# One block for three stages: engine programs strung together, third row shifts and second keys at other places in SyncE's order, lead units one head earlier

## What was changed

The block of each stage goes; each stage function now returns its five engine programs, and one block runs them in order. Four places in the order of work go with it.

- The lead units stand in heads 19 to 30, and no longer in heads 20 to 31. TensorE's loop therefore has 9 rounds and not 10.
- The row shifts of the third group are spread by SyncE at the start of `attend`'s program, and no longer after the last stores of `project`.
- The load of the second keys stands in `project`, behind the stores of heads 18 and 19, and no longer at the start of `attend`.
- The queries of the fourth group are loaded with the first three, in `project`.

```diff
@@ first loads @@
-FIRST_LOADS = 2 + UPFRONT
+FIRST_LOADS = 2 + QRING
@@ project @@
-        LEADS_AT = HEADS - UPFRONT * UNITS
+        LEADS_AT = HEADS - 1 - UPFRONT * UNITS
...
-            return h - LEADS_AT if h >= LEADS_AT else None
+            return h - LEADS_AT if 0 <= h - LEADS_AT < UPFRONT * UNITS else None
...
-        block = stack.enter_context(nc.Block())
-
-        @block.gpsimd
-        def _(pool):
+        def pool_program(pool):
@@ project, SyncE @@
-                sp.wait_ge(q_st[par], 16 * (UPFRONT + 1))
+                sp.wait_ge(q_st[par], 16 * (QRING + 1))
...
             for t in range(5, HEADS // 2):
                 store_queries(t)
-                g = (unit(2 * t + 1) or 0) // UNITS
-                if unit(2 * t + 1) == UNITS * g + UNITS - 1:
-                    spread_of(sp, sh, r_scr, g)
+                if t == (KEYS_AT + KSTEPS) // 2:
+                    sp.wait_ge(sh.k_lo, KSTEPS)
+                    sp.dma_start(sh.kraw, k_scr[0, 1]).then_inc(sh.k_ld, 16)
+                for g in range(LEAD):
+                    if 2 * t + 1 == LEADS_AT + UNITS * (g + 1):
+                        spread_of(sp, sh, r_scr, g)
@@ project, TensorE @@
-            for h in range(LEADS_AT, HEADS):
+            for h in range(LEADS_AT // 2 * 2, HEADS):
                 pe.wait_ge(wq_lo, h + 3)
                 for half in range(2):
                     q_half(h // 2, h % 2, half)
-                    lead_piece(nc, pe, sh, sa, unit(h), half)
+                    if unit(h) is not None:
+                        lead_piece(nc, pe, sh, sa, unit(h), half)
+        return pool_program, sp_program, act_program, dve_program, pe_program
@@ attend, SyncE @@
-            load_k(1)
+            spread_of(sp, sh, r_scr, LEAD)
             for par in range(2):
                 sp.wait_ge(sh.q_st[par], 16 * (HEADS // 2 + 1))
-            load_q(3)
@@ cross_attention_ffn @@
+        with nc.Block() as block:
...
+            @block.tensor
+            def _(pe):
+                for programs in stages:
+                    programs[4](pe)
```

More of the change, by code:

```diff
@@ L89, in __init__ @@
         self.q_ld = [sem(f"q_loaded{p}") for p in range(QRING)]
+        self.k_ld = sem("k_loaded")
         self.k_first, self.v_ld = sem("first_k_loaded"), sem("v_loaded")
@@ L414, in _, with sp_program @@
                     load_wq(t, par)
-        @block.sync
-        def _(sp):
+        def sp_program(sp):
             def load_wk(g):
@@ L490, in _, with act_program @@
                 store_queries(t)
-                g = (unit(2 * t + 1) or 0) // UNITS
-                if unit(2 * t + 1) == UNITS * g + UNITS - 1:
-                    spread_of(sp, sh, r_scr, g)
-        @block.scalar
-        def _(act):
+                if t == (KEYS_AT + KSTEPS) // 2:
[4 more added lines that the diff above has]
+                        spread_of(sp, sh, r_scr, g)
+        def act_program(act):
             act.sem_inc(h_hi, H_B)
@@ L602, in _, with dve_program @@
                     values_hi(nc, sh, 0, v_part(h))
-        @block.vector
-        def _(dve):
+        def dve_program(dve):
             dve.sem_inc(h_lo, H_B)
@@ L780, in _, with pe_program @@
                         shifts_of(nc, dve, sh, unit(h) // UNITS)
-        @block.tensor
-        def _(pe):
+        def pe_program(pe):
             pe.sem_inc(xt_done, KC)
@@ L892, in attend @@
         oacc = stack.enter_context(nc.psum_tensor("out_acc", [P, 2, 512], F32))
-        k_ld, v_ld = sem("k_loaded"), sh.v_ld
+        k_ld, v_ld = sh.k_ld, sh.v_ld
         q_ld = sh.q_ld
@@ L1657, in cross_attention_ffn, with _ @@
         sh = Shared(nc, stack, sem)
-        project(nc, sem, sh, x, ctx_t, wq, wk, wv, k_scr, v_scr, q_scr, r_scr, m_scr, w_scr)
+        stages = [project(nc, sem, sh, x, ctx_t, wq, wk, wv, k_scr, v_scr, q_scr, r_scr, m_scr, w_scr)]
         entry = Entry(nc, stack)
-        attend(nc, sem, sh, entry, wo, k_scr, v_scr, q_scr, o_scr, r_scr)
-        output(nc, sem, sh, entry, x, wo, wgt, wut, wdt, (inv_g, inv_u, inv_i, s_wg, s_wu, s_wd), o_scr, out)
+        stages.append(attend(nc, sem, sh, entry, wo, k_scr, v_scr, q_scr, o_scr, r_scr))
+        stages.append(output(nc, sem, sh, entry, x, wo, wgt, wut, wdt, (inv_g, inv_u, inv_i, s_wg, s_wu, s_wd), o_scr, out))
+        with nc.Block() as block:
+            @block.gpsimd
+            def _(pool):
+                for programs in stages:
+                    programs[0](pool)
+            @block.sync
+            def _(sp):
+                for programs in stages:
+                    programs[1](sp)
+            @block.scalar
+            def _(act):
+                for programs in stages:
+                    programs[2](act)
+            @block.vector
+            def _(dve):
+                for programs in stages:
+                    programs[3](dve)
+            @block.tensor
+            def _(pe):
+                for programs in stages:
+                    programs[4](pe)
 _INS = ["x", "ctx_4096", "L0_xattn_Wq", "L0_xattn_Wk", "L0_xattn_Wv", "L0_xattn_Wo", "L0_ffn_w_gate", "L0_ffn_w_up", "L0_ffn_w_down",
```

## The computation

```python
# x: (4, 256, 512), ctx: (4, 1601, 512); layernorm over the last axis, no affine part
h = layernorm(x)
kv_in = concatenate([ctx, h], axis=1)                     # 1857 rows
q = (h @ Wq).reshape(4, 256, 4, 8, 128)                   # 32 heads
k = (kv_in @ Wk).reshape(4, 1857, 4, 128)                 # 4 key/value heads
v = (kv_in @ Wv).reshape(4, 1857, 4, 128)
scores = einsum('bqhgd,bkhd->bhgqk', q, k) / sqrt(128)
attn = softmax(scores)
x = x + einsum('bhgqk,bkhd->bqhgd', attn, v).reshape(4, 256, 4096) @ Wo
# then x = x + ffn(layernorm(x)): int8-style quantised gate, up and down products, inner size 256
```

## Where the time went without the edit

| what | value |
| --- | --- |
| median of 3 runs | 2320.02 us (2319.81 to 2324.64) |
| the profiled execution | 2325.28 us, its span 2323.3 us |
| TensorE matmul busy | 2235.4 us, 96% of the span |
| VectorE, ScalarE, GpSimd busy | 1817.7, 1543.6, 1189.8 us |
| scores (line 1022) on TensorE | first 551.1 us, last 2043.6 us |
| output products (line 1632) on TensorE | first at 2062.3 us |

### One profiled run, no edit

The page is one execution under the profiler, slowest core; times in us unless marked ns, Lnnn a source line. Parts: engine busy times, 40 slices in busy tenths (PEclk is TensorE's granted clock), DMA queues, the critical chain, the costliest instruction groups (busy, mean ns, idle before and its releaser), DMA issues. The chain is left out here.

```text
span 2323.3 us, 49625 instructions
## 1 busy us (share of the span) xinstructions
PE 2235.4 (96%) x18768; PEld 1629.6 (70%) x18768; DVE 1817.7 (78%) x2806; ACT 1543.6 (66%) x2751; POOL 1189.8 (51%) x1070
## 2 busy tenths in 40 slices
PE   8999999996999999999999999999999999988995
PEld 6888878873666666666666666666666676776774
DVE  4454434564999999999999999999999999756776
ACT  4333223424888888888888888888888888853231
POOL 1000001113777777777777777777777777841000
PEclk9999999997999999999999999999999999999997
DMA  7554336452222222221223222222122222255330
GB/s 258 156 184 153 121 104 187 151 112 90 45 45 59 62 58 46 53 67 49 55 45 75 45 59 45 74 47 59 45 72 49 59 45 44 54 158 158 92 97 29
DMA packets 330748, 197.87 MB, mean 85 GB/s; under 512 B 180580, under 2 KB 293380, under 8 KB 330532
## 3 DMA queue, kind: packets, MB, share of 16 engines
q1 hardware_dynamic: 320004, 157.59, 26.0%
q0 software_dynamic: 10528, 37.37, 5.7%
HBM read 128.68 MB, written 66.22 MB: 84 GB/s over the span
## 5 line engine op out<-in xcount | busy, mean ns | idle before, releaser
L951 POOL TENSOR_TENSOR probs_t<-probs,probs_t 128x512 f16<-128x512 f32 (+1 forms) x960 | 1105.5, 1159 | 423.2 <-ACT probs_t L1077 404.6
L1068 ACT ACTIVATE probs<-scores_below,score_scales 128x512 f32<-128x512 f32 (+1 forms) x960 | 686.3, 715 | 215.3 <-DVE scores_below L1135 208.3
L1022 PE MATMUL scores_t<-queries_pair,keys_pair 128*128 128x512 f16 (+1 forms) x2880 | 783.7, 382 | 27.7 <-PEq L264 14.1
L1040 PE MATMUL out_acc<-values_hi,probs_t 128*128 128x129 f16 (+1 forms) x7680 | 808.1, 220 | 1.2 <-POOL probs_t L951 1.2
L1040 PEld LDWEIGHTS out_acc<-values_hi,probs_t 128*128 128x128 f16 (+1 forms) x7680 | 623.9, 97 | 112.6 <-POOL probs_t L951 1.5
L1040 PE MATMUL out_acc<-values_lo,probs_t 128*128 128x128 f16 (+1 forms) x3840 | 701.5, 218 | 0.0
L1135 DVE TENSOR_TENSOR scores_below<-scores_t,row_shifts_all 128x512 f32<-128x512 f32 (+1 forms) x960 | 644.4, 675 | 57.5 <-PE scores_t L1022 57.3
L1077 ACT ACTIVATE probs_t<-probs 128x512 f16<-128x512 f32 (+1 forms) x960 | 588.9, 614 | 0.0
L190 DVE TENSOR_REDUCE piece_mins<-lead_scores 128x1 f32<-128x1024 f32 x488 | 543.7, 1114 | 32.6 <-PE lead_scores L182 28.0
L1040 PEld LDWEIGHTS out_acc<-values_lo,probs_t 128*128 128x128 f16 (+1 forms) x3840 | 377.4, 98 | 111.7 <-issue 0.4
L1022 PEld LDWEIGHTS scores_t<-queries_pair,keys_pair 128*128 128x128 f16 (+1 forms) x2880 | 258.0, 99 | 265.9 <-DVE scores_below L1135 47.4
(11 more groups left out here) (181 smaller groups left out, 1978.8 us busy)
## 6 DMA issues: line engine op xcount, KB each, us to landing
queries_scratch<-q_rows SPq DMA_DIRECT2D x32, 512.0 KB, 3.0
queries_pair<-queries_scratch SPq DMA_DIRECT2D x128, 128.0 KB, 4.4
row_shifts_all<-row_shift_scratch SPq DMA_DIRECT2D x64, 256.0 KB, 4.5
heads_scratch<-out_rows_turned SPq DMA_DIRECT2D x256, 64.0 KB, 3.8
raw_area<-heads_scratch SPq DMA_DIRECT2D x64, 256.0 KB, 2.7
fresh_area<-keys_scratch SPq DMA_DIRECT2D x16, 929.0 KB, 7.1
values_scratch<-kv_slots SPq DMA_DIRECT2D x56, 256.0 KB
fresh_area<-values_scratch SPq DMA_DIRECT2D x16, 896.0 KB
```

The source lines that it names most:

```text
L951: nc.gpsimd.tensor_tensor(pt[0:n, g % 2, c, LO, :], pe_[0:n, m % ERING, :], pt[0:n, g % 2, c, HI, :], ALU.subtract).then_inc(lo_done, 1)
L1022: last = nc.tensor.matmul(sc[0:n, m % SRING, :], ks[:, j % 2, a, c * P:c * P + n], sh.queries_of(g)[:, b, :], start=k == 0, stop=k == 2)
L1040: last = nc.tensor.matmul(oacc[:, n % 2, 0:cols], pt[0:r, g % 2, c, p, u * P:(u + 1) * P], rhs[0:r, j % 2, c, 0:cols], start=c == 0 and te ...
L1068: nc.scalar.activation(pe_[0:n, m % ERING, :], dt[0:n, m % DRING, :], ACT.Exp, scale=sh.score_scale[0:n, B + b:B + b + 1]).then_inc(e_done, 1)
```

## Expected

TensorE, busy for 96% of the span, was taken to bound the kernel, with its idle time gathered where stages meet. The terms 14 + 2 + 2 + 4.5 = 22.5 us took 2320.0 to about 2297 us, range 2290 to 2305 us.

## Measured

Faster: a run takes 0.87% less time than it did.

| | median | runs |
| --- | --- | --- |
| before | 2321.81 us | 2319.81 to 2324.64, 4 runs |
| changed | 2301.09 us | 2299.66 to 2302.17, 4 runs |

The ratio is 0.9913, with a 95% interval of 0.9897 to 0.9929: 20.7 us less by the medians. The profiled execution took 2302.0 us, its span is 2299.0 us, against 2325.28 us and 2323.3 us before.

A forecast was written before the change was run, and what follows sets the result against it.

The forecast's parts named there:

- 14 us off in this place: First meeting, before the first scores: TensorE's 14.06 us gap goes, as only SyncE still waits for the written shifts; 14 us.
- The waits inside the first stage: TensorE's 2.41 us in front of a lead unit: SyncE's first wait for written shifts starts about 2 us earlier; 2 us.
- The wait for the second keys: First group: ScalarE's 2.03 us wait goes, because the second keys will have landed long before; 2 us.
- the gain of 4.5 us at the second meeting: TensorE idles 5.52 us there; its first two pieces have their operands ready, so it can go straight on; 4.5 us.
- part of the gain might come back as a wait: Second meeting, third piece: SyncE loads its heads only after its last stores, busy until 2060.7 us; no separate size.
- The clock: Just after the first gap it was 0.50 of full speed; it may stay up and give a little more, unsized.
- The rival, that the gaps were instruction fetch: Both gaps: fetch returns inside the single block, early keys and moved shifts delay query stores; about 2326 us; slower: 0.02.

## Review

### Why the prediction was right in its sum and wrong at the second meeting

The prediction was 2297 us from 2320 us, a gain of 22.5 us, with a range of 2290 to 2305 us. Measured were 2301.09 us and a gain of 20.7 us (ratio 0.9913, interval 0.9897 to 0.9929); on another occasion the same kernel gave 0.9885 (0.9863 to 0.9907). That the sum came so near is in part luck: the gains ahead of the second meeting were sized too small and the gain at it too large, and the two errors offset each other.

**The main cause is SyncE's wait for the written row shifts, which stood ahead of the first meeting of the engines.** TensorE had idled 14.06 us there. With the spread of the third group's shifts (their write to DRAM and the read back to all partitions) alone moved behind the meeting, in the kernel before with its three blocks, the gap was 4.14 us and the kernel took 0.9945 of its time before (0.9926 to 0.9964). So about 10 of the 14 us are this one move. With the lead units (the rough scores that give the row shifts) one head earlier too, and still three blocks, the gap was 2.57 us; the single block took those last 2.6 us. The forecast step, 14 us off in this place, held in full: the changed kernel has no gap there. The single block, the most visible part of the change, took the smallest share of this gap, and with three blocks and every other move the ratio was 0.9911 (0.9881 to 0.9942), which can't be told from that of the single block.

**The waits inside the first stage were mis-sized.** The forecast took 2 us off for them. TensorE's idle time in front of the lead units fell from 8.7 us to 2.7 us, and the first scores came 19.1 us sooner, of which 14.06 us are the gap and 5 us this. Over all profiles it is less: TensorE was done with the first stage at 536.8 to 537.8 us in three kernels with the late lead units, and at 532.0 to 535.3 us in five profiles with the early ones, 3.2 us by the means. I had read one wait of 2.41 us and left out the rest of them and the projection of 4.44 us that followed it, where others took 3.0 us. With the lead units put back by a head in the changed kernel the idle time was 7.7 us again, which shows the cause; the time of the kernel did not show it (ratio 0.9899, 0.9873 to 0.9926).

**The wait for the second keys was sized rightly, but most of it had another cause.** The forecast took 2 us off because these keys would be loaded long before. From the first scores to the first product with values the traces show 23.0 us before and 20.8 us after, and ScalarE no longer waits for the keys. But with the spread of the third shifts alone moved, and the keys loaded as late as before, that wait was gone too and the same stretch took 21.4 us. So 1.6 of the 2.2 us follow from SyncE's move, and 0.6 us are left for the early load, which no run moved alone.

**The failed step is the gain of 4.5 us at the second meeting.** The gap of 5.52 us did go. Against it stands a new wait of 6.33 us in front of the third piece of the output product, and the piece itself ran at a lower clock, 5.46 us instead of 3.00 us. The first two pieces, which the forecast took as 7.30 us of work, took 5.70 us at full clock, so the third was wanted 1.6 us sooner still. At the eleventh piece nothing was left of the gain: it started 36.1 to 36.8 us after the last product of the second stage in three kernels with three blocks, and 36.3 to 36.9 us after it in three profiles of the single block with this order of loads. At the first piece of the second batch it was 57.5, 55.5 and 55.3 us against 54.5, 53.1 and 54.7 us, 2.0 us by the means; to the end of the kernel 263.7 to 266.8 us against 263.5 to 264.6 us. So by the means at most 2 us were kept where 4.5 us were forecast. The prediction did name SyncE's last stores, and that part of the gain might come back as a wait, but it looked at SyncE alone. The cause is GpSimd: freed of the meeting, it issued four weight loads, 2 MB, 3.75 us ahead of the heads' load instead of 0.45 us behind it. The heads' load then took 6.3 us. With the weights held back until the heads were there it took 3.4 us; with the heads' loads ahead of the last stores TensorE's wait was 1.85 us and the eleventh piece came 5 to 6 us sooner, measured from the last product.

The Trainium skill, DMA: Bandwidth & Descriptors, section "Issuing engines are not separate DMA queues", says that transfers started by different engines "interleave with each other, regardless of the engine that started them"; the 6.3 and 3.4 us of the same load agree with that.

The clock followed the gaps. In the kernel before it stood at 0.50, the lower level of 1.2 GHz, from 551 to 556 us after the idle 14 us; in the changed kernel it was 1.00 from 500 us to 547 us, fell to 0.53 from 547 to 552 us, and was 0.50 from 2046 to 2052 us, after the new wait of 6.33 us. The Trainium skill, TensorE: Matmul & The Clock Gate, section "Part 1: The HAM clock gate", has the two levels of 1.2 and 2.4 GHz and an idle engine falling to the lower; the stretches behind the 14 us and the 6.33 us agree. What the clock was worth in the first group no run isolates. At the third piece it cost 2.5 us, of which 1.6 us are the cost that the first two pieces had paid in the kernel before.

The rival, that the gaps were instruction fetch and would come back inside one block, fell: the meetings ended soon after the last engine's work. With the spread alone moved the scores started 0.5 us after VectorE's last instruction; at the second meeting the third stage started 1.6 us after SyncE's last store had been issued, in the kernel before and in the changed one with three blocks; and no such gap shows in the single block. What stays open is the difference between the two ratios of the changed kernel, 0.9913 and 0.9885. The kernel before took 2321.81 us at first and 2331.43 us on the other occasion, from which there is no trace of it.

### What to carry to other kernels

At a meeting of engines, look for who arrives last and what it waits for: a DMA issuer that waits for its own write to land can hold up four compute engines, and moving that wait behind the meeting can be worth more than removing the meeting (here 9.9 us of the first gap against 2.57 us). When a meeting goes, list the transfers that each engine will now start sooner, by size, and compare their order with that of the transfers the critical engine needs first; the small urgent load belongs ahead of the large ones. An engine's program order can also hold landed data: check which operand the converting engine takes first (with the weights held back, heads that had landed lay for 5 us behind the conversion of weights that landed later).

### What the runs showed of the hardware

Leaving a block and entering the next cost little by itself: with the spread alone moved, TensorE's next matmul came 0.5 us after VectorE's last instruction ended (541.48 to 541.96 us), and at the second meeting of the changed kernel with three blocks 1.55 us after SyncE had issued its last store (2047.13 to 2048.68 us). A write of 2 KB of row shifts to DRAM, and the wait for its landing, took 9.4 us before and 11.4 us in the changed kernel; the load of 929 KB of keys has a median of 7.1 us from issue to landing. The size said nothing about the wait; why the small write takes so long no run isolates. A load of 256 KB took 3.4 us with no weights ahead of it and 6.3 us behind 2 MB of another engine's loads.
